# Issuing the load of the tree's weights before the batch loop of its stage, not inside it

## The edit

The two loads of the tree's weights are issued between the end of the second stage and the loop over the batches, ahead of SyncE's wait for the first batch's row maxima. Their sizes, their semaphore and the wait for it stay as they are.

```diff
@@ -2542,11 +2542,10 @@
             for it in batches():
                 attend_sp(sp, "f0", E0)
             loop_end(TURNS)
+            sp.dma_start(W2N[:, 0, :], w2s[0:128, :]).then_inc(w2_in, 16)
+            sp.dma_start(W2N[0:127, 1, :], w2s[128:NODES, :]).then_inc(w2_in, 16)
             for it in batches():
                 attend_sp(sp, "f1", 1)
-                if it == 0:
-                    sp.dma_start(W2N[:, 0, :], w2s[0:128, :]).then_inc(w2_in, 16)
-                    sp.dma_start(W2N[0:127, 1, :], w2s[128:NODES, :]).then_inc(w2_in, 16)
             loop_end()
             for it in batches():
                 sp.wait_ge(arrive, 4 * (it + 1))
```

## What the kernel has to compute

```python
h = h + _L1_ffn_ref(_layernorm(h, axis=-1), ...)    # causal attention of 4 heads, then 8 gated experts, top 2
h = h + _L2_attn_ref(_layernorm(h, axis=-1), ...)   # attention without heads
h = h + _L2_ffn_ref(_layernorm(h, axis=-1), ...)    # a binary tree of 255 nodes
...
# in _L2_ffn_ref, the tree: w2s is (255, 64, 64) float32
for i in range(DEPTH + 1):
    nodes_i = all_nodes[i]
    t_i = jnp.einsum('td,tdo->to', flat_x, w2s[nodes_i]) + b2s[nodes_i]
    out = out + t_i * path_weights[:, i][:, None]
```

## Where the time went without the edit

| what | us |
|---|---|
| median of 3 runs | 3330.73 (3329.05 to 3335.09) |
| the profiled execution, its own time | 3335.09 |
| its span in the profile | 3333.2 |
| TensorE busy | 2895.0 (87%) |
| VectorE busy | 1922.1 (58%) |
| ScalarE busy | 1139.5 (34%) |
| GpSimd busy | 598.5 (18%) |
| all transfers, mean | 6 GB/s |

### One profiled run, no edit

How to read it: one execution, slowest core, us unless ns; L and a number is a source line. 1 busy time by engine, 2 the same in 40 slices (tenths; PEclk the granted TensorE clock), 3 DMA queues, 4 the chain that set the end, 5 groups by cost and what they waited for, 6 DMA issues and landing times.

```text
span 3333.2 us, 53899 instructions
## 1 busy us (share of the span) xinstructions
PE 2895.0 (87%) x22181; PEld 1910.1 (57%) x22181; DVE 1922.1 (58%) x3352; ACT 1139.5 (34%) x1769; POOL 598.5 (18%) x383
## 2 busy tenths in 40 slices
PE   7888788888887888899989989998999888797888
PEld 4555354554554646676466557646854565564656
DVE  5666772753735724454454464335634877859595
ACT  3333215335244152332032113203211546455453
POOL 3343500000000000000500320050014323305041
PEclk9989858688786898799989989898989999989999
DMA  3000000000000000000000000000000000000000
GB/s 136 6 6 1 1 2 1 1 2 1 1 2 1 1 2 1 28 26 1 0 2 1 1 1 2 1 0 1 2 1 1 1 1 3 1 4 1 4 1 3
DMA packets 11086, 20.73 MB, mean 6 GB/s; under 512 B 9449, under 2 KB 9689, under 8 KB 9945
## 3 DMA queue, kind: packets, MB, share of 16 engines
q1 hardware_dynamic: 10840, 17.29, 1.4%
HBM read 16.17 MB, written 0.76 MB: 5 GB/s over the span
## 4 chain that ended last, share of the span: by engine, by line
PE 49%; DVE 23%; DVEq 8%; issue 7%; ACT 4%; POOL 3%; PEldq 2%; ACTq 1%; PEld 1%; DMA 1%; POOLq 1%; SPq 0%
PE psum L406 9%; PE psum L2017 5%; PE psum L2018 5%; DVEq L2302 5%; DVE mx L986 4%; PE psum L426 4%; DVE SCB L2303 4%; PE psum L941 3%; PE psum L926 3%; PE psum L445 3%; PE psum L884 2%; PE psum L1650 1%; PE psum L417 1%; PE psum L798 1%; ACT FB L433 1%
## 5 line engine op out<-in xcount | busy, mean ns | idle before, releaser
L406 PE MATMUL psum<-identb 128*128 128x128 bf16 x9457 | 634.2, 236 | 45.0 <-DVEq L2258 14.4
L406 PEld LDWEIGHTS psum<-identb 128*128 128x128 bf16 x9457 | 612.2, 107 | 81.6 <-issue 38.3
L2080 POOL TENSOR_TENSOR FB<-FB 124x2048 f32<-124x2048 f32 (+4 forms) x60 | 111.6, 1860 | 1944.1 <-DVEq L2066 1937.3
L2243 POOL TENSOR_TENSOR SCB<-SCB,FB 128x744 f32<-128x744 f32 x128 | 226.3, 1768 | 494.7 <-DVE SCB L2303 465.7
L986 DVE TENSOR_REDUCE mx<-psum 124x2 f32<-124x248 f32 (+2 forms) x360 | 252.6, 755 | 42.6 <-PE psum L891 26.7
L973 ACT ACTIVATE SCB<-psum 124x744 f32<-124x744 f32 x360 | 215.7, 651 | 93.8 <-PE psum L929 71.7
L392 ACT ACT_TABLE_LOAD x85 | 109.1, 1283 | 398.3 <-DVEq L2388 293.5
L884 PE MATMUL psum<-FB 96*124 96x124 bf16 (+2 forms) x720 | 199.9, 361 | 51.2 <-DVE mx L986 40.9
L2303 DVE TENSOR_TENSOR_SCAN SCB<-SCB,psum 128x743 f32<-128x743 f32 x128 | 217.8, 1702 | 10.4 <-issue 0.9
L2150 PE MATMUL psum<-SCB,weights 128*128 128x372 f32 x512 | 184.5, 482 | 16.0 <-POOL SCB L2243 16.0
L2017 PE MATMUL psum<-tree_w,FB 128*124 128x512 f32 x384 | 196.5, 592 | 0.0
(11 more groups left out here) (441 smaller groups left out, 5058.3 us busy)
## 6 DMA issues: line engine op xcount, KB each, us to landing
weights<-pack_dram SPq DMA_DIRECT2D x3, 1497.0 KB, 17.9
tree_w<-selectors_dram SPq DMA_DIRECT2D x1, 2048.0 KB, 10.4
tree_w<-w2s_dram SPq DMA_DIRECT2D x1, 2048.0 KB
tree_w<-w2s_dram SPq DMA_DIRECT2D x1, 2032.0 KB
tree_w<-ups_dram SPq DMA_DIRECT2D x1, 1920.0 KB, 11.8
vtok<-x_dram SPq DMA_DIRECT2D x8, 186.0 KB
tree_w<-selectors_dram SPq DMA_DIRECT2D x1, 960.0 KB, 6.0
weights<-pack_dram SPq DMA_DIRECT2D x1, 790.0 KB, 4.1
```

What stands on the lines that cost most here:

```text
L406: pe.matmul(PS[:, bank, 384:512], identb[:, :], identb[:, :], start=True, stop=True)
L2243: pool.tensor_tensor(RC[k % 2], RS[k % 2], CS[k % 2], ALU.mult).then_inc(S(f"a3{dn}_read"), 1)
```

## A guess before measuring

The prediction took TensorE to set the pace where the change acts. From 3330.7 us, a 33.5 us stall and 2 us for the lost clock gave 3366 us, expected between 3352 and 3373 us.

## Measured

Slower: a run takes 1.1% more time than it did.

The kernel after takes 3366.97 us (median of 10 runs, 3351.43 to 3373.57) against 3327.7 us before (median of 10, 3322.51 to 3346.69). These two medians are 39.3 us apart, but the runs of the kernel after scatter over 22 us; the ratio estimated from the runs is 1.0108, with a 95% interval of 1.0088 to 1.0128, which is some 36 us slower (29 to 43). The profiled execution has a span of 3367.1 us, against 3333.2 us before.

The account below looks back on a forecast made before the run.

Parts of the forecast that it names:

- The tail on one engine: Weight loads, SyncE's queue: 127-row load lies on one DMA engine of 16, 26 GB/s, 84 us from issue to end.
- the stall: TensorE's second round of scores, batch 0 only: waits for the small copies until about 1441.5 us, 33.5 us lost.
- The small copies behind it: Three copies issued at 1404.7 us: part of each lies on the load's engine, served in order, landing about 1441.5 us.
- A side sum: Duration of the 127-row load: 2,032 KB at 26 GB/s is 78 us.
- The clock: TensorE after its idle wait: granted clock drops to 0.50, the 1.2 GHz level, for a stretch; 2 us added.
- No gain on the other side: Tree's weights, needed only late in the batch: nothing waited for them, so loading them earlier gains nothing.

## Review

### Why the prediction was right

**The tail on one engine.** The change puts two loads, of 128 and of 127 rows of 16 KB, ahead of three small urgent copies in SyncE's queue. The prediction read the long stretch at DMA share 0.06 and 26 GB/s as one DMA engine of 16 that carries the whole 127-row load, with 84 us from issue to end. After the change the 127-row load was issued at 1355.47 us and its last packet ended at 1439.46 us, 84.0 us later, as before. Each row takes one packet of 0.61 us; 127 + 8 packets, the 8 being this engine's share of the 128-row load, are 82.6 us, and in the trace they follow one another for 83.3 us. With the 127 rows cut into 112 and 15, the same bytes in the same early place, the tail and the stall were gone and the kernel took 1.0007 of the time before (0.999 to 1.0024).

**The small copies behind it.** This step was an assumption in the prediction: that part of each copy lies on the same engine and is served in order. The packets show it: of the copies' twelve rows of 1488 bytes nine moved within 1.4 us while the load ran, and three, one of each copy, only 35.3 us later, straight behind its last packet. With the loads issued by ScalarE, so that they stood in another queue, those three rows took turns with the 16 KB packets, TensorE waited 5.0 us, and the kernel took 1.0022 of the time before (1.0001 to 1.0042). The Trainium skill, "DMA: Bandwidth & Descriptors", in the sections on queues, rings and completion order and on why a DMA increments its semaphore by 16, says that a load of 127 partitions gets one DMA engine, that a smaller split uses the lowest-numbered ones, that each engine consumes its ring in order, and that it round-robins between queues packet by packet. The share of 0.06, the three late rows and the turns agree with that: when ScalarE issued the loads, a 16 KB packet and a packet of the copies' queue (a row of 1488 bytes, or 4 bytes) came one after the other, so that the rows were 1.29 us apart. The traces do not number the engines.

**The main cause.** TensorE's second round of scores in the first batch needs all twelve rows. It waited 34.6 us for them, in one piece, with every compute engine idle. The measured loss is some 36 us (ratio 1.0108, 1.0088 to 1.0128, so 29 to 43 us), and the two profiled spans differ by 33.9 us: the wait is the loss, within what the runs can tell.

**The size.** The prediction put the stall at 33.5 us and it was 34.6. It had TensorE go on 84.1 us after the load's issue, and it was 85.1: 84.0 us to the end of the tail, as forecast, and 1.1 us from there to the first matmul, where the prediction left 0.1. A side sum was off without harm: 2,032 KB are 2.08 MB, which at 26 GB/s take 80 us and not 78; by the packets, 127 x 0.612 us, they take 77.7. The forecast of 3366 us came within 1 us of the median, and that part is luck: it started from 3330.7 us, while the kernel before has a median of 3327.7 in the later runs, and the runs of the kernel after spread from 3351 to 3374. With the 127-row load alone moved ahead, and the 128-row load left behind the copies, the wait was still 32.4 us and the ratio 1.0102 (1.0071 to 1.0132), so that the 128-row load accounts for 2.2 us of the wait.

**The clock.** The prediction added 2 us for an idle TensorE that loses its clock. The granted clock was 1.00 when TensorE fell idle, 0.50, the 1.2 GHz level, from about 1411 us on, and still 0.50 for the first 4 us of work behind the wait. From the first matmul of the second round of scores to the first matmul on the attention output (line 1732) it took 15.7 us after (1440.53 to 1456.27) and 14.1 us before (1407.95 to 1422.09): 1.6 us. The two ends of that stretch in TensorE's timeline, kernel before, then kernel after:

```profile
1422.09 0.87 PE L1732 MATMUL psum<-weights,SCB 128*124 128x128 f32 x6 [0.76 <-DVEq L1010]
...
1456.27 0.87 PE L1732 MATMUL psum<-weights,SCB 128*124 128x128 f32 x6 [0.76 <-DVEq L1010]
```

**No gain on the other side.** TensorE needs the tree's weights only late in the batch, so that their earlier landing was worth nothing. The version with the 127 rows cut into 112 and 15 shows it: with the weights' last packet at 1367 us the time was as before.

### What to carry to other kernels

Before moving a load earlier, look at what is issued behind it on the same queue and how the load is spread over the DMA engines. Here 127 rows in one load went through one engine and took 84 us from issue to end, while the same rows as 112 and 15, behind the same 128 rows, were over 17 us after the first issue. A transfer that is off the critical path is harmless only while nothing urgent stands behind it; either cut it so that it spreads (112 + 15 rows), put it on another queue, or leave it behind the urgent copies. In a profile, a DMA share of 0.06, one sixteenth, that goes on for tens of microseconds is the sign.

### What the runs showed of the hardware that was not expected

- With the one-engine load issued first, SyncE's issue of the 128-row load behind it took 33.18 us, against 0.36 to 0.45 us for the same load in the other kernels, and 15 engines stood still meanwhile; 53 of the 127 rows had started when those engines began. In the kernel after, nothing was issued behind the 127-row load for 47 us, so no such hold shows there.
- An engine that had work in two queues took one packet of each in turn, and a 4-byte packet had a turn of its own: each of the three copies, with one row on that engine, was therefore held up there by two 16 KB packets (1.22 us).
- With the 127 rows cut into 112 and 15, the last part of the loads moved at 216 to 254 GB/s with all engines busy, and its 16 KB packets took 1.08 us in the median; those of the kernel after took 0.61 us, at up to 426 GB/s. It cost nothing here, and why was not tried.
